# Context keys loaded by feature and rotated in place by GpSimd; one larger unit for the second layer's first tile; new orders of work

## The edit

1. The host hands the context over in three forms, each padded to 32 rows or columns a head: keys by feature, keys by feature with neighbouring features exchanged, and values by token, with the ones that sum the weights. Each goes straight to where it is used (512 KB each for one batch). The tables of cosines and sines come by feature too (`rope_k`).
2. GpSimd rotates the keys in place: 12 operations of 128 x 512 elements. The turns of keys, their copies by ScalarE, ScalarE's copies of the context into `vals`, the fills and the old rotation of keys are gone. The queries are rotated as before, with their padding loaded (`pads`, 512 KB a batch).
3. In layer 2 the first tile, which has 128 keys, is one unit of 4 groups and not two of 2.
4. `ORDER` of all engines and the list of banks are new. Layer 1 takes tile 0 of both batches, then tile 1 of batch 1, then tile 1 of batch 0; before, both tiles of batch 0 came first. The casts of layer 2's keys go by groups, not by tile of keys.

```diff
-PAIRS = 2
+PARTS = 2
+UNITS_OF_BATCH = [(1, 0, 0), (1, 0, 1), (1, 1, 0), (1, 1, 1), (2, 0, 0), (2, 1, 0), (2, 1, 1)]
...
+            def load_tables():
+                queue.dma_start(rope_k_sb[:], rope_k).then_inc(tables_loaded, 16)
+
+            def load_k(b):
+                queue.dma_start(feat["k2"][b][:], ctx[b, 0]).then_inc(k_loaded[b], 16)
+                queue.dma_start(swapped[b][:], ctx[b, 1]).then_inc(k_loaded[b], 16)
+
+            def load_vals(b):
+                queue.dma_start(vals[2][b][:], ctx[b, 2].rearrange(by_head, t=TT, h=HEADS)).then_inc(vals_loaded[b], 16)
+
+            def load_pads(b):
+                queue.dma_start(rotated[b][:], pads).then_inc(pads_loaded[b], 16)
...
-            def rotate_cos(b):
-                once(ctx_loaded, 32)
-                pool.tensor_tensor(rot_a["k"][b][:].rearrange("p t (h d) -> p t h d", d=DH),
-                                   ctx_t[b].rearrange("p t (h d) -> p t h d", d=DH),
-                                   rope_sb[:, 1, 0].unsqueeze(2).broadcast_to([P, TT, HEADS, DH]), ALU.mult)\
-                    .then_inc(ra_done["k"][b], 1)
+            def rope_cos(b, j):
+                once(tables_loaded, 16)
+                pool.wait_ge(k_loaded[b], 32)
+                k = feat["k2"][b][:, 2 * j:2 * j + 2, :]
+                pool.tensor_tensor(k, k, rope_k_sb[:, 0].unsqueeze(1).broadcast_to([P, 2, SEQ]), ALU.mult)\
+                    .then_inc(k_cos[b], 1)
+
+            def rope_sin(b, j):
+                once(tables_loaded, 16)
+                pool.wait_ge(k_loaded[b], 32)
+                s = swapped[b][:, 2 * j:2 * j + 2, :]
+                pool.tensor_tensor(s, s, rope_k_sb[:, 1].unsqueeze(1).broadcast_to([P, 2, SEQ]), ALU.mult)\
+                    .then_inc(k_sin[b], 1)
+
+            def rope_sum(b, j):
+                pool.wait_ge(k_cos[b], j + 1)
+                pool.wait_ge(k_sin[b], j + 1)
+                k = feat["k2"][b][:, 2 * j:2 * j + 2, :]
+                pool.tensor_tensor(k, k, swapped[b][:, 2 * j:2 * j + 2, :], ALU.add).then_inc(feat_done["k2"][b], 1)
...
-        def groups_of(u):
-            return range(PER_UNIT * u, PER_UNIT * (u + 1))
+        def groups_of(a, t, u):
+            return range(GROUPS) if a == 2 and t == 0 else range(PER_UNIT * u, PER_UNIT * (u + 1))
```

More of the change, by code:

```diff
@@ L76 @@
[L76 to L105, removed]
+        ("xn_out", 0, 0), ("idx_out", 0, 0), ("xn_out", 0, 1), ("xn_out", 1, 0), ("idx_relu", 0, 0), ("xn_out", 1, 1),
@@ new lines @@
+        ("maskT_out", 0, 0), ("m_out", 1, 0, 0, 1), ("maskT_out", 1, 0), ("idx_out", 0, 1), ("idx_relu", 0, 1),
+        ("m_out", 1, 1, 0, 0), ("idx_relu", 1, 1), ("cast", "k2", 1, 0), ("exp", 1, 0, 0, 0, 0),
+        ("exp", 1, 0, 0, 0, 1), ("m_out", 1, 1, 0, 1), ("exp", 1, 0, 0, 1, 0), ("cast", "k2", 1, 1),
+        ("oT_out", 1, 0, 0, 0), ("exp", 1, 0, 0, 1, 1), ("exp", 1, 1, 0, 0, 0), ("exp", 1, 1, 0, 0, 1),
+        ("exp", 1, 1, 0, 1, 0), ("oT_out", 1, 0, 0, 1), ("exp", 1, 1, 0, 1, 1), ("maskT_out", 1, 1),
@@ new lines @@
+        ("cast", "k2", 0, 0), ("cast", "k2", 0, 1), ("oT_out", 1, 1, 0, 0), ("oT_out", 1, 1, 0, 1),
+        ("m_out", 1, 1, 1, 0), ("of_out", 0, 0), ("maskT_out", 0, 1), ("m_out", 1, 1, 1, 1), ("of_out", 1, 0),
+        ("exp", 1, 1, 1, 0, 0), ("exp", 1, 1, 1, 0, 1), ("m_out", 1, 0, 1, 0), ("exp", 1, 1, 1, 1, 0),
+        ("exp", 1, 1, 1, 1, 1), ("oT_out", 1, 1, 1, 0), ("turn_out", "q", 0, 0), ("cast", "q2", 0, 0),
+        ("oT_out", 1, 1, 1, 1), ("turn_out", "q", 1, 0), ("cast", "q2", 1, 0), ("m_out", 1, 0, 1, 1),
@@ new lines @@
+        ("of_out", 1, 1), ("exp", 1, 0, 1, 0, 0), ("exp", 1, 0, 1, 0, 1), ("m_out", 2, 0, 0, 0),
+        ("exp", 1, 0, 1, 1, 0), ("exp", 1, 0, 1, 1, 1), ("oT_out", 1, 0, 1, 0), ("turn_out", "q", 1, 1),
+        ("cast", "q2", 1, 1), ("oT_out", 1, 0, 1, 1), ("exp", 2, 0, 0, 0, 0), ("m_out", 2, 1, 0, 0),
+        ("exp", 2, 0, 0, 0, 1), ("of_out", 0, 1), ("m_out", 2, 1, 1, 0), ("oT_out", 2, 0, 0, 0),
+        ("exp", 2, 1, 0, 0, 0), ("exp", 2, 1, 0, 0, 1), ("turn_out", "q", 0, 1), ("m_out", 2, 1, 1, 1),
@@ new lines @@
+        ("cast", "q2", 0, 1), ("exp", 2, 1, 1, 0, 0), ("exp", 2, 1, 1, 0, 1), ("oT_out", 2, 1, 0, 0),
+        ("x2T_out", 0, 0), ("m_out", 2, 0, 1, 0), ("m_out", 2, 0, 1, 1), ("exp", 2, 1, 1, 1, 0),
+        ("oT_out", 2, 1, 1, 0), ("gexp", 0, 0), ("exp", 2, 1, 1, 1, 1), ("x2T_out", 1, 0), ("exp", 2, 0, 1, 0, 0),
+        ("exp", 2, 0, 1, 0, 1), ("exp", 2, 0, 1, 1, 0), ("exp", 2, 0, 1, 1, 1), ("oT_out", 2, 1, 1, 1),
+        ("gexp", 1, 0), ("oT_out", 2, 0, 1, 0), ("hw_out", 0, 0), ("oT_out", 2, 0, 1, 1), ("hw_out", 1, 0),
@@ new lines @@
+        ("topk_max", 0, 0, 4), ("topk_replace", 0, 0, 4), ("topk_max", 1, 0, 0), ("topk_max", 0, 0, 5),
+        ("topk_replace", 0, 0, 5), ("topk_replace", 1, 0, 0), ("topk_max", 0, 0, 6), ("topk_max", 1, 0, 1),
+        ("topk_replace", 1, 0, 1), ("topk_max", 1, 0, 2), ("topk_replace", 0, 0, 6), ("topk_replace", 1, 0, 2),
+        ("topk_max", 0, 0, 7), ("topk_max", 1, 0, 3), ("topk_replace", 0, 0, 7), ("topk_replace", 1, 0, 3),
+        ("topk_max", 1, 0, 4), ("topk_replace", 1, 0, 4), ("mask", 0, 0), ("topk_max", 1, 0, 5),
@@ new lines @@
+        ("topk_replace", 1, 0, 5), ("topk_max", 1, 0, 6), ("bias_sum",), ("topk_replace", 1, 0, 6),
+        ("topk_max", 1, 0, 7), ("maxima", 1, 0, 0, 0, 0), ("topk_replace", 1, 0, 7), ("mask", 1, 0),
+        ("maxima", 1, 0, 0, 0, 1), ("maxima", 1, 0, 0, 1, 0), ("maxima", 1, 0, 0, 1, 1), ("maxima", 1, 1, 0, 0, 0),
+        ("maxima", 1, 1, 0, 0, 1), ("maxima", 1, 1, 0, 1, 0), ("maxima", 1, 1, 0, 1, 1), ("center",),
+        ("topk_max", 0, 1, 0), ("topk_max", 1, 1, 0), ("topk_replace", 1, 1, 0), ("topk_replace", 0, 1, 0),
@@ L189, with decoder_layer @@
 USES = [(step, n) for step in ORDER["tensor"]
-        for n in (range(PAIRS) if step[0] in PAIR_STEPS else range(1) if step[0] in BANK_STEPS else ())]
+        for n in (range(PARTS) if step[0] in PAIR_STEPS else range(1) if step[0] in BANK_STEPS else ())]
 TAKEN = dict(zip(USES, (int(c) for c in "".join(BANKS_TAKEN.split())), strict=True))
-def decoder_layer(nc, x, ctx_in_dram, wi, biases, wqk, wv, bo, wo_gh, wb, rope, pads, tri, out):
+def decoder_layer(nc, x, ctx, wi, biases, wqk, wv, bo, wo_gh, wb, rope, rope_k, pads, tri, out):
     with ExitStack() as stack:
@@ L231, in decoder_layer @@
         xn, xnT = each("xn", [P, TT, DIM]), each("xnT", [P, HALVES, SEQ])
-        xn2, o1T, x2T = xn, xnT, each("x2T", [P, TT * DIM])
-        ctx_both = sb("ctx_both", [P, BATCH, TT, DIM])
-        ctx_t = [ctx_both[:, b] for b in range(BATCH)]
+        xn2, o1T, x2T = xn, xnT, each("x2T", [P, HALVES, SEQ])
         stats, mv = each("stats", [P, TT, 6]), {i: each(f"mv{i}", [P, TT, 2]) for i in (1, 2, 3)}
@@ L243, in decoder_layer @@
         feat_b = {t: each(f"feat_b_{t}", [P, GROUPS, SEQ], BF16) for t in ("q1", "k1", "q2", "k2")}
-        rotated = {t: each(f"rotated_{t}", [P, TT, HEADS, TILE]) for t in ("q", "k")}
-        rot_a = {"q": each("rot_a_q", [P, TT, DIM]), "k": x2}
-        rot_b = {"q": each("rot_b_q", [P, TT, DIM]), "k": [r[:].rearrange("p (t d) -> p t d", t=TT) for r in x2T]}
-        x2T = [r[:].rearrange("p (f s) -> p f s", f=HALVES) for r in x2T]
+        swapped = each("swapped", [P, GROUPS, SEQ])
+        rotated = each("rotated", [P, TT, HEADS, TILE])
+        rot_a, rot_b = each("rot_a", [P, TT, DIM]), each("rot_b", [P, TT, DIM])
         vals = {a: each(f"vals{a}", [P, TT, HEADS, TILE]) for a in (1, 2)}
         neg_max = {a: each(f"neg_max{a}", [P, TT, HEADS]) for a in (1, 2)}
-        m_rows = {a: each(f"m_rows{a}", [PER_UNIT * TILES, TT, UNITS, P]) for a in (1, 2)}
+        m_rows = {a: each(f"m_rows{a}", [HEADS, TT, UNITS, P]) for a in (1, 2)}
         expo = each("expo", [P, SLOTS, TILES, 4 * P])
@@ L479, in fill_ones @@
             def fill_ones():
-                for v in (*vals[1], *vals[2]):
+                for v in vals[1]:
                     ins = pool.memset(v[:, :, :, DH:], 1.0)
@@ new lines, in rotate_sin @@
+            def rotate_sin(t, b, n):
+                pool.wait_ge(ln_done[b], nth_norm(2, n))
+                pool.wait_ge(rope_scaled[b], n + 1)
+                rotate_apart(pool, rot_b[b][:, n], xn2[b][:, n], rope_own[b][:, 1, n], n).then_inc(rb_done[b], 1)
+            def rotate_sum(t, b, n):
+                once(pads_loaded[b], 16)
+                pool.wait_ge(ra_done[b], n + 1)
+                pool.wait_ge(rb_done[b], n + 1)
+                pool.tensor_tensor(rotated[b][:, n, :, 0:DH], rot_a[b][:, n].rearrange(heads_apart, d=DH),
+                                   rot_b[b][:, n].rearrange(heads_apart, d=DH), ALU.add).then_inc(rot_done[b], 1)
@@ L582, in project_out @@
                 src = bank_of("project", t, b)
-                for n, g in enumerate(groups_of(u)):
+                for n, g in enumerate(groups_of(1, 0, u)):
```

(50 more changed lines are left out.)

377 lines of the change are left out of this document (170 added, 207 removed), and 6 rows, old and new, of the table BANKS_TAKEN.

## What the kernel has to compute

```python
x = x + attn(layernorm(x))             # layer 1: top-64 of keys 0..127 by relu(q_idx @ k_idx), and keys 128..255
x = x + dilated(layernorm(x), ctx, ctx)    # layer 2: keys and values are the context
x = x + ffn(layernorm(x))              # 8 experts of rank 16, top 2

def _xpos(x, downscale):               # rotation by position, of queries and keys of layer 2
    x1, x2 = x[:, :, ::2], x[:, :, 1::2]
    rot = stack([-x2, x1], axis=-1).reshape(x.shape)
    return x * cos2 + rot * sin2

# dilated: for (segment, ratio) in (256,1), (512,2), (1024,4): causal softmax over the queries and keys
# of the same residue, and the three outputs weighted by their log-sum-exp
```

## Baseline

| what | us |
|---|---|
| time, median of 3 runs (lowest, highest) | 115.89 (115.68, 116.05) |
| profiled execution, its own time | 115.82 |
| its span, slowest core (core 1; all cores 111.0 to 114.1) | 114.1 |
| PE busy | 95.2 (83%) |
| PE weight loads busy | 68.1 (60%) |
| DVE busy | 80.8 (71%) |
| ACT busy | 70.1 (61%) |
| POOL busy | 48.3 (42%) |
| exps (L621), 32 | 28.1 |
| reductions of maxima (L716), 32 | 33.5 |

### One profiled run, no edit

The page is one execution under the profiler, slowest core; times in us unless marked ns, Lnnn a source line. Parts: engine busy times, 40 slices in busy tenths (PEclk is TensorE's granted clock), DMA queues, the critical chain, the costliest instruction groups (busy, mean ns, idle before and its releaser), DMA issues.

```text
span 114.1 us, 3526 instructions; the slowest of 8 cores (111.0 to 114.1 us)
## 1 busy us (share of the span) xinstructions
PE 95.2 (83%) x1361; PEld 68.1 (60%) x1361; DVE 80.8 (71%) x234; ACT 70.1 (61%) x143; POOL 48.3 (42%) x113
## 2 busy tenths in 40 slices
PE   3969999989798988898889998966687797989670
PEld 1347898856566656566647675743554585876330
DVE  0554495779999698898479863986926996098851
ACT  4025659999948973646674549736487548973410
POOL 7852398079900000003500046622896407666440
PEclk9999999999999999999999999999999999999985
DMA  4689930000000000000000000000000000000031
GB/s 79 160 197 265 264 98 0 3 0 11 1 1 0 6 1 6 3 0 7 0 6 0 3 6 0 6 3 3 3 7 0 7 1 1 6 6 0 0 117 67
DMA packets 4111, 3.83 MB, mean 34 GB/s; under 512 B 512, under 2 KB 3968, under 8 KB 4096
## 3 DMA queue, kind: packets, MB, share of 16 engines
q1 hardware_dynamic: 4096, 3.62, 11.9%
HBM read 3.03 MB, written 0.52 MB: 31 GB/s over the span
## 4 chain that ended last, share of the span: by engine, by line
PE 42%; DVE 24%; ACT 13%; issue 9%; POOL 5%; DMA 4%; SPq 2%; DVEq 0%; ACTq 0%; POOLq 0%
PE pair L828 14%; DVE neg_max_b L716 13%; ACT expo_b L621 6%; PE pair L962 5%; DMA x_in_b<-in_x 4%; PE pair L907 3%; PE pair L868 3%; PE pair L937 3%; PE pair L848 3%; ACT feat_q_b L584 2%; DVE o_b L723 2%; PE pair L854 2%; DVE stats_b L679 1%; ACT feat_b_q_b L596 1%; PE pair L840 1%
## 5 line engine op out<-in xcount | busy, mean ns | idle before, releaser
L716 DVE TENSOR_REDUCE neg_max_b<-pair 128x4 f32<-128x1024 f32 (+1 forms) x32 | 33.5, 1084 | 8.6 <-PE pair L828 8.6
L621 ACT ACTIVATE expo_b<-pair 128x1024 f32<-128x1024 f32 (+1 forms) x32 | 28.1, 913 | 14.4 <-PE pair L828 14.3
L468 POOL TENSOR_TENSOR var_eps_b<-mv_b,eps_t 128x1 f32<-128x1 f32 x12 | 2.4, 197 | 44.5 <-DVE mv_b L681 44.5
L828 PE MATMUL pair<-feat_q_b,feat_k_b 32*128 32x128 f32 x448 | 17.0, 284 | 2.9 <-DVE neg_max_b L716 1.3
L828 PEld LDWEIGHTS pair<-feat_q_b,feat_k_b 32*128 32x128 f32 x448 | 14.1, 186 | 6.5 <-issue 3.4
L962 PE MATMUL pair<-expo_b,vals_b 128*32 128x128 f32 x448 | 15.1, 275 | 0.6 <-POOL expo_b L533 0.3
L962 PEld LDWEIGHTS pair<-expo_b,vals_b 128*32 128x32 f32 x448 | 11.5, 109 | 3.0 <-issue 1.7
L533 POOL TENSOR_SCALAR_AFFINE_SELECT expo_b<-expo_b 128x512 f32<-128x512 f32 x16 | 10.0, 646 | 3.6 <-ACT expo_b L621 3.5
L699 DVE MAX8 max_b<-work_b 128x8 f32<-128x128 f32 x32 | 8.9, 289 | 3.1 <-issue 2.6
L627 ACT ACTIVATE oT_b<-pair 128x256 f32<-128x256 f32 x16 | 6.1, 383 | 5.7 <-PE pair L962 5.5
L703 DVE MATCH_REPLACE8 work_b<-max_b,work_b 128x128 f32<-128x128 f32 x32 | 8.7, 275 | 0.0
(11 more groups left out here) (108 smaller groups left out, 175.4 us busy)
## 6 DMA issues: line engine op xcount, KB each, us to landing
x_in_b<-in_x SPq DMA_DIRECT2D x4, 128.0 KB, 3.2
wqk_sb<-in_wqk SPq DMA_DIRECT2D x2, 256.0 KB, 5.1
ctx_both<-in_ctx SPq DMA_DIRECT2D x1, 512.0 KB, 6.7
out<-x_in_b SPq DMA_DIRECT2D x4, 128.0 KB, 1.8
wo_gh_sb<-in_wo_gh SPq DMA_DIRECT2D x1, 392.0 KB, 7.3
wv_sb<-in_wv SPq DMA_DIRECT2D x1, 256.0 KB, 5.9
pads_sb<-in_pads SPq DMA_DIRECT2D x1, 256.0 KB, 8.0
feat_q_b<-m_rows_b SPq DMA_DIRECT2D x16, 4.0 KB
```

The costliest lines, as they stand in the source:

```text
L621: act.activation(expo[b][:, slot_of(a, t, u), 2 * pr:2 * pr + 2, 0:width], pair_of(("scores", a, b, t, u), pr)[:, :, 0:width], ACT.Exp, sc ...
L716: dve.tensor_reduce(dst, src, AX.X, ALU.max, negate=True).then_inc(mx_done[b], 1)
L828: return pe.matmul(dst, lhsT, rhs, start=start, stop=stop, tile_position=(TILE * i, 0), skip_group_check=True)
```

## A guess before measuring

The prediction took a relay of TensorE, VectorE and ScalarE (42%, 24%, 13% of the chain) to bound the kernel. Gains of 2.0 and 0.5 us and a 0.3 us loss gave 115.9 - 2.5 + 0.3 = 113.7 us, range 111.0 to 116.8.

## On the chip

Faster: a run takes 4.6% less time than it did.

The kernel after took 110.67 us (median of 4 runs, 110.33 to 110.77) and the kernel before 115.97 us beside it (median of 4, 115.68 to 116.4): the ratio is 0.954, with a 95% interval of 0.950 to 0.958, so 5.3 us less. The forecast was 113.7 us with a range from 111.0 us, so the direction was right and the size less than half of what came.

A forecast was written before the change was run, and what follows sets the result against it.

The forecast's parts named there:

- new orders worth 0.5 us: Both batches' first tiles now go side by side and share waits: 0.5 us of gain added.
- The removed work at the chain's shares, 2.0 us: Estimated 3 us off TensorE, 5 off ScalarE, 0.5 off VectorE, weighted by chain shares: 1.3 + 0.6 + 0.1 = 2.0 us.
- The larger unit's cheaper instructions: Second layer's first tile: 8 reductions of 5.1 us become 4 of twice the elements; exps, small copies, row turns halved in number.
- What was added: GpSimd's key rotations, a possible VectorE mask delay beside GpSimd, and larger loads: 0.3 us of loss for these.
- GpSimd's 12 rotations: GpSimd rotates keys in 12 operations of 512 elements at 1.26 us each, 15.2 us.
- The first key sum: Ends at about 33.6 us; ScalarE's cast of it stands ahead of the first exp, which began at 34.6 us: just in time.
- The loads: Grow from about 3.1 MB to about 6.7 MB, some 25 us at 265 GB/s, done near 30 us, just ahead of first row loads.
- The way to slower: Loads land late, GpSimd starts 2 to 3 us later, first exps are held back as much: 117.0 us; slower overall had 0.24.

## Afterwards

### Why the prediction was right in its direction and too small

**The main cause.** The 5.3 us come from two parts of the change that gain nothing alone. The first part is the new orders, with the banks and the unit of four groups that they are written around. They let tiles enter layer 2 earlier: on core 4 the second tile leaves layer 1 at 50.7 us, not 63.0 us, and the third at 60.6 us, not 67.3 us, and the stretch from the last sum of layer 1 to the last sum of layer 2 shrinks from 27.7 to 23.6 us, 4.1 of the core's 5.8 us (the same on the other cores within 0.1 us, but for one of the kernel before). Three runs show that this stretch doesn't come from the keys' path or from instruction sizes. With the path alone in the old orders it stayed 27.7 us. With turns and copies put back into the new kernel it stayed 23.6 us. With the large unit's exps and reductions split in two it stayed 23.6 us, and the kernel took 110.7 us. The second part is the work that left TensorE and ScalarE. With as many turns and copies put back into the new orders the kernel took 115.7 us, against 116.0 us of the kernel before: what layer 2 gained was lost ahead of it. And with the lighter path alone in the old orders it took 118.1 us. That early tiles are what shortens the stretch is argued from these marks and not shown, and they are not enough: with the first tile in two small units that share banks, the second tile left layer 1 at 52.5 us and the stretch still took 30.4 us.

**The step that failed: new orders worth 0.5 us.** The forecast gave the side-by-side run of both batches' first tiles 0.5 us, by no row at all. The orders were the largest part of the diff and got 0.5 of the 2.5 us counted as gain. In the stretch where they act they measured 4.1 us. The times at which the four tiles leave layer 1 were in the trace of the kernel before, and the forecast didn't set the new lists' succession of tiles against them. The sum also took the orders and the removed work as independent, 0.5 + 2.0 us. Measured, they are not: orders without the relief are worth 0.4 us (115.7 us, a ratio of 0.994), relief without the orders costs 2.1 us (118.1 us), and both together are worth 5.3 us.

**The removed work at the chain's shares, 2.0 us.** The forecast took 3, 5 and 0.5 us off TensorE, ScalarE and VectorE and weighted them with 42%, 13% and 24%. The busy times fell about so for the first two (on core 4 by 2.4 and 4.9 us, and by 2.8 us on VectorE), but the weighting failed. A share of the chain over the whole span says nothing of an instruction at one place. With only the path changed the time rose by 2.1 us, because ScalarE's casts now waited for GpSimd ahead of the first exps and opened a gap of 3.5 us on TensorE where 8 of the turns had stood. In the new orders turns and copies of the same size cost 5.0 us and ScalarE's copies alone 0.6 us. The 2.0 us lie between and are the price of none. The forecast also called GpSimd and the DMA queues off the chain; the line that it read gives them 5% and 4% of it.

**The larger unit's cheaper instructions.** The forecast counted 0.5 us less of VectorE, as the 8 reductions of 5.1 us became 4 of twice the size, and some of ScalarE. The 4 took 4.7 us, but splitting them and the exps again changed nothing that can be measured (110.72 against 110.67 us, in intervals of about half a per cent).

**What was added.** GpSimd's 12 rotations were sized rightly, 15.2 us forecast and 15.0 us measured. The first key sum was forecast for 33.6 us, counted from the slowest core before, and was ready at 31.7 us on the slowest core after. There the first cast began at 31.7 us and the first exp at 33.8 us, held by TensorE's scores and not by the keys. The loads ended near 29 us, as forecast (near 30 us). The 0.3 us set aside for all this can't be told apart in the result.

**The way to slower.** Late keys that hold up the first exps were named as the strongest way to slower, at 117.0 us. In the new orders it didn't happen. In the old ones something like it did, though by the order of the casts and not by late loads: with the path alone ScalarE waited 2.7 us for GpSimd ahead of the first exp, TensorE waited 3.5 us for that exp, then ran at a granted clock of 0.60, and the time was 118.1 us. With the casts behind the exps the loss was 1.1 us, not 2.1 us.

**What stays open.** The orders, the banks and the merging of a tile's steps into one unit were not separated, nor was the change of banks tried alone. The large unit in the old orders (126.8 us) and the small units in the new ones (124.3 us) both lost by sharing banks, so they show that the parts belong together, not what each is worth. The 1.3 us won between the first exp and the last sum of layer 1, the same on all cores, are not split between the path and the orders. The 0.8 us ahead of the first exp are smaller than the 3 us by which that mark differs between the cores of one execution.

### What to carry to other kernels

Where engines run fixed lists, price a reordering by the times at which each tile leaves one stage and may enter the next, not by busy time. Work taken off an engine counts only where the wait behind it ends last: removed in the old orders it gained nothing, put back in the new ones it cost more than twice its time on TensorE. So a sum of separate prices can miss both ways, as here 0.4 us and -2.1 us made 5.3 us together. A change of unit, banks and orders is one change; moving one of them without the others cost more here (8.7 and 13.6 us) than the whole gained.

### What the runs showed of the hardware

A pause of TensorE cost twice, by itself and by the clock behind it. In the run with the path alone the products behind the 3.5 us pause took 1.82 and 1.94 us, not 1.17 and 1.08 us. In the run with small units in the new orders TensorE waited 1.00, 1.04 and 1.06 us (until 72.0, 74.4 and 76.6 us); its granted clock was 1.00 up to 73.5 us, then 0.58 up to 81 us and 0.50 up to 88 us.

The cores of one execution don't begin alike. In the kernel before, the first 16 products of `wi_sb` took 1.06 to 1.22 us for each four on cores 1 and 2 and 0.61 to 0.71 us on the other six, with a granted clock of 1.00 recorded on both between 6 and 14 us. The first exps of these two came at 34.6 and 34.1 us, the others' at 31.7 to 32.4 us. The time is that of the slowest core, so such a beginning is in it; what decides which cores have it is open.

VectorE slowed down beside GpSimd in some operations. The sum `x_b<-x_b,o_b`, two inputs in SBUF, took 1.18 us at 77.97 us of core 4 of after, begun 0.19 us behind GpSimd's selects on `expo_b`, and 0.43 us at 86.60 us, with GpSimd idle. In the kernel before the mask took 1.15 us beside GpSimd at 28.89 us, and the first mask of the same core 0.22 us at 21.70 us, with GpSimd idle. Reductions from PSUM kept their 1.2 us beside GpSimd. It goes the other way too, and who begins first matters: at 50.24, 53.65, 62.97 and 75.69 us of core 4 of after VectorE's `rot_a_b<-xn_b,rope_own_b`, two inputs in SBUF, began 0.04 us ahead of a GpSimd product of 128 x 128 elements. VectorE took its 0.42 or 0.43 us, and that GpSimd product 0.76 us, where the equal one right behind it took 0.51 us.

```profile
75.69 0.42 DVE L741 TENSOR_TENSOR rot_a_b<-xn_b,rope_own_b 128x256 f32<-128x256 f32 x1
75.73 0.76 POOL L368 TENSOR_TENSOR rot_b_b<-xn_b,rope_own_b 128x128 f32<-128x128 f32 x1
76.45 0.51 POOL L369 TENSOR_TENSOR rot_b_b<-xn_b,rope_own_b 128x128 f32<-128x128 f32 x1
```

The Trainium skill (GPSIMD Engine Reference, 1. Specifications) says that GpSimd shares its SBUF interfaces with VectorE, with contention where VectorE has two SBUF inputs or runs in a mode that reads through two ports; the trace agrees with its 1.18 against 0.43 us.
